# Attention loop of a transformer block: all 128x128 TensorE work of a slot moved ahead of the score tiles

### What does this kernel compute?

```python
# x, ctx: (32, 128, 128); 16 heads of 8; 8 experts, top 1
q = layernorm(x) @ Wq.T + bq ; k = ctx @ Wk.T + bk ; v = ctx @ Wv.T + bv
attn = softmax(q k^T * 8**-0.5)              # for each head, 128 x 128
x = x + (attn @ v) @ Wo.T + bo
h = layernorm(x)
e = argmax(h @ Wr + br)                      # the router, for each token
y = gelu(gelu(h @ W1[e] + b1[e]) @ W2[e] + b2[e]) @ W3[e] + b3[e]
out = x + y
```

### Which lines change?

TensorE: `normed_t`, `normed2_t`, `values`, `project`, `out_t`, `shift_t`, `heads_t`, `keys_queries` and `small` now follow `scores_t` in one stretch; `scores` and `weighted` come last, followed directly by the next slot's `scores_t`. ScalarE: `early` (the copies to `xnT`, `x2T` and `Vst`) moves from behind the four exponentials to behind the first; `heads_out` and `shift_out` move from behind the second exponential to behind the third; `late` goes ahead of `sums_out`. VectorE: `residual` goes ahead of `quotients`, and the router step 1 goes between the first and the second maximum. No operation is added or removed.

```diff
 (TensorE)
                 if seq(i):
                     scores_t(i)
+                p, v, q = pair_if(i, -4), pair_if(i, -1), pair_if(i, 7)
+                if p is not None:
+                    normed_t(p, i)
+                if q is not None:
+                    normed2_t(q, i)
+                if v is not None:
+                    values(v, i)
+                if seq(i - 4):
+                    project(i - 4)
                 if seq(i - 2):
                     out_t(i - 2)
-                if seq(i - 4):
-                    project(i - 4)
                 if seq(i + 1):
                     shift_t(i + 1)
                 if seq(i - 3):
                     heads_t(i - 3)
-                p, v, q = pair_if(i, -4), pair_if(i, -1), pair_if(i, 7)
-                (normed_t, values, normed2_t)
-                if seq(i + 2):
-                    scores(i + 2)
-                if seq(i - 1):
-                    weighted(i - 1)
                 if p is not None:
                     keys_queries(p)
                 if i == -4:
                     spin(12)
                 if i % 2:
                     small(i)
+                if seq(i + 2):
+                    scores(i + 2)
+                if seq(i - 1):
+                    weighted(i - 1)
 (ScalarE)
                 if seq(i):
                     exponentials(i, 0)
+                early(i)
+                if seq(i):
                     exponentials(i, 1)
+                    exponentials(i, 2)
                 if seq(i - 3):
                     heads_out(i - 3)
                 if seq(i + 1):
                     shift_out(i + 1)
                 if seq(i):
-                    exponentials(i, 2)
                     exponentials(i, 3)
-                early(i)
+                late(i)
                 if seq(i - 1):
                     sums_out(i - 1)
-                late(i)
 (VectorE)
+                if seq(i - 4):
+                    residual(i - 4)
                 if seq(i - 2):
                     quotients(i - 2)
+                if seq(i + 2):
+                    maxima(i + 2, 0)
                 (router step 1: places, choice)
-                if seq(i - 4):
-                    residual(i - 4)
-                for t in range(2):
-                    if seq(i + 2):
-                        maxima(i + 2, t)
+                if seq(i + 2):
+                    maxima(i + 2, 1)
```

### What does the profiler show before the change?

The page is one execution under the profiler, slowest core; times in us unless marked ns, Lnnn a source line. Parts: engine busy times, 40 slices in busy tenths (PEclk is TensorE's granted clock), DMA queues, the critical chain, the costliest instruction groups (busy, mean ns, idle before and its releaser), DMA issues.

```text
span 362.6 us, 11651 instructions
## 1 busy us (share of the span) xinstructions
PE 336.5 (93%) x3795; PEld 286.2 (79%) x3795; DVE 196.0 (54%) x632; ACT 206.5 (57%) x597; POOL 211.2 (58%) x359
## 2 busy tenths in 40 slices
PE   8769999999999999999987798999999999999980
PEld 8655777677776777776766697999999999999980
DVE  2155667787787887776855470233444334443320
ACT  1235777677677667676564201666666666666640
POOL 4875456767699798897635861144444444444431
PEclk9977999999999999999999899999999999999996
DMA  5999400000000000000110192121122211221100
GB/s 137 309 400 417 161 4 2 2 2 4 16 16 32 32 17 31 16 32 31 33 47 32 64 200 73 38 68 47 52 65 65 61 48 59 65 65 56 44 14 0
DMA packets 19161, 25.91 MB, mean 71 GB/s; under 512 B 3234, under 2 KB 14372, under 8 KB 19120
## 3 DMA queue, kind: packets, MB, share of 16 engines
q1 hardware_dynamic: 15760, 18.52, 16.0%
q0 software_dynamic: 2784, 6.32, 5.2%
q10 hardware_dynamic: 576, 0.53, 0.8%
HBM read 17.86 MB, written 7.95 MB: 71 GB/s over the span
## 4 chain that ended last, share of the span: by engine, by line
PE 75%; ACT 7%; POOL 5%; issue 4%; DMA 3%; SPq 2%; DVE 1%; POOLq 0%; ACTq 0%
PE bank L526 19%; PE bank L305 10%; PE bank L512 10%; PE bank L367 5%; PE bank L535 5%; PE bank L353 5%; PE bank L312 4%; ACT Ex L565 3%; PE bank L325 3%; PE bank L403 3%; POOL scratch L978 3%; PE bank L432 2%; PE bank L404 2%; PE bank L334 2%; PE bank L411 2%
## 5 line engine op out<-in xcount | busy, mean ns | idle before, releaser
L691 DVE TENSOR_REDUCE NM<-bank 128x4 f32<-128x512 f32 x128 | 83.6, 673 | 25.6 <-PE bank L353 25.4
L565 ACT ACTIVATE Ex<-bank 128x512 f32<-128x512 f32 x128 | 70.5, 613 | 36.3 <-PE bank L312 36.3
L1018 POOL DMA_INDIRECT out<-OUT,G x39 | 38.7, 992 | 72.6 <-DVE OUT L893 70.8
L526 PE MATMUL bank<-H,W2s 128*128 128x128 f32 x624 | 76.1, 275 | 0.0
L526 PEld LDWEIGHTS bank<-H,W2s 128*128 128x128 f32 x624 | 72.8, 192 | 0.0
L877 DVE COPY Ws<-WAll 128x774 f32 x39 | 22.0, 565 | 80.5 <-PE bank L535 79.0
L654 ACT ACTIVATE H<-bank,Ws 128x128 f32<-128x128 f32 x78 | 28.7, 367 | 44.0 <-PE bank L526 44.0
L645 ACT ACTIVATE H<-bank,Ws 128x128 f32<-128x128 f32 x156 | 44.5, 368 | 5.0 <-PE bank L512 2.4
L512 PE MATMUL bank<-GT,Ws 128*128 128x128 f32 x312 | 41.4, 276 | 1.2 <-ACT GT L636 1.2
L305 PE MATMUL bank<-Qm,Kf 32*128 32x512 f32 x256 | 39.0, 668 | 0.9 <-DVE NM L691 0.9
L512 PEld LDWEIGHTS bank<-GT,Ws 128*128 128x128 f32 x312 | 38.0, 192 | 1.7 <-ACT GT L636 1.7
(11 more groups left out here) (103 smaller groups left out, 519.7 us busy)
## 6 DMA issues: line engine op xcount, KB each, us to landing
G<-scratch SPq DMA_DIRECT2D x39, 128.5 KB, 2.1
W2All<-in_w SPq DMA_DIRECT2D x8, 512.0 KB, 10.3
WAll<-in_wa SPq DMA_DIRECT2D x8, 387.0 KB, 10.3
Rows<-in_x SPq DMA_DIRECT2D x7, 256.0 KB, 5.6
ctxs<-in_ctxT SPq DMA_DIRECT2D x7, 256.0 KB, 5.8
scratch<-PadTile SPq DMA_DIRECT2D x5, 128.5 KB, 4.9
out<-OUT,G POOLq DMA_INDIRECT x39, 2.4
scratch<-PadTile ACTq DMA_DIRECT2D x4, 128.5 KB, 4.7
```

The lines of the kernel that those rows point to most:

```text
L526: ins = mm(ps2[h][:, 0:P], W2s[:, u, f * D2 + h * P:f * D2 + (h + 1) * P], H1[:, u, f, :], start=(f == 0), stop=(f == 3))
L565: A(Ex[:, n % 2, t * 512:(t + 1) * 512], psT[t][:, :], ACT.Exp, scale=SCALE).then_inc(S["exp_done"], 1)
L691: V.tensor_reduce(NM[:, n % 2, 32 * t:32 * t + NJ], (psT[0], psT[1], psS[0], psS[1])[t][:, :].rearrange("p (a b) -> p a b", b=P), axis=AX. ...
L1018: G_.indirect_dma_start(out=out, out_offset=bass.IndirectOffsetOnAxis(ap=G[:, c % NG6, 2 * D:ROW].bitcast(I32), axis=0), in_=OUT[:, c % NU ...
```

### How long did it take before?

| what | us |
|---|---|
| profiled execution, device time | 364.41 |
| its span in the trace | 362.6 |
| TensorE matmul busy, 3795 instructions | 336.5 (93%) |
| ScalarE busy, 597 instructions | 206.5 (57%) |
| VectorE busy, 632 instructions | 196.0 (54%) |
| GpSimd busy, 359 instructions | 211.2 (58%) |
| one exponential (L565), mean of 128 | 0.613 |
| one maximum (L691), mean of 128 | 0.673 |
| `Sh` copy (L559), at 143.99 us | 0.28 |
| second router step (L750), at 143.66 us | 0.34 |
| TensorE matmul busy in 140 to 170 us, granted clock 1.00 | 29.41 |

### Did it help?

New time over old: 1.042, so slower.

The changed kernel takes 380.34 us (median of 4 runs, 379.81 to 381.2) against 364.75 us before (4 runs beside it): ratio 1.042, 95% interval 1.0387 to 1.0453. It is slower by 15.6 us. One of the four executions of the kernel in experiment 4 ran in a slower state (395.07 us at a lower granted clock) and is left out of its median.

The account below looks back on a forecast made before the run. The prediction took TensorE to bound the attention loop, with waits inside its slots. Even slots -3 us, odd slots +6, fewer changes of work -1, expert half unchanged: +2 us, 367 us, range 359 to 373.

Parts of the forecast that it names:

- Even slots gain: Even slots: the fourth score tile's 0.6 us residual wait goes; slots about 5.5 us with router step, 5.2 without; -3 us.
- The second maximum comes too late, 0.5 us: Even slots: scores start about 1.1 us nearer the next transposed scores, whose second tile needs this maximum; 0.5 us back.
- The odd slot is 1.46 + 3.15 + 1.01 = 5.6 us: Odd slots: weighted sums wait for the Sh copy, there at about 3.15 us; 0.4 us more, 16 times, +6 us.
- Fewer changes between whole-array and tiled work save 1 us: Attention loop on TensorE: fewer such switches save perhaps 0.1 us in some slots, -1 us in all.
- The way to the other side: Attention loop: copies overlap closely, maxima come in time, both slots near 5.2 us, kernel 359 us; faster by over 0.3%: 0.35.

Follow-up runs that it names:

- experiment 4: The changed kernel with keys_queries and small put back behind the weighted sums on TensorE, the other moves kept: 387.40 us, ratio 1.0635.

### Why was the prediction wrong?

The main cause of the measured outcome: on ScalarE and VectorE, the copy or the maximum that TensorE needs next came too late for the new order of TensorE, in every pair of slots and once more in the first slots. In the steady slots two chains did this side by side: ScalarE's copies to `x2T` and `Vst` stood in front of the second exponential and of the `Sh` copy (the shifts, copied out of the bank that the weighted sums write), and VectorE's maxima, with the router's logits behind them, came after score tiles that now stood at the end of the slot. Of the 15.8 us between the two profiles, 8.6 lie in slots 6 to 30 and 7.2 ahead of slot 6.

The runs that show it:

- With the order of before in the slots below 4 alone, the kernel took 373.6 us instead of 380.3; 5.1 us of the gain lay in the loop.
- With score tiles, weighted sums and projections back in their places on TensorE, and ScalarE's new order kept, a pair of slots took 12.48 us against 11.61 in the changed kernel and 10.86 before, waiting for ScalarE alone.
- With the Sh copy one exponential sooner the pair stayed at 11.62 us, and with the router's two reads ahead of the maxima it took 11.39; with both moves 11.21, and the kernel 374.1 us (378.7 and 380.8 with one of them).
- With these two moves, the order of before in the first slots, and router step 1 taken out from between the maxima, and TensorE still in the changed order from slot 4 on, it took 366.3 us and a pair 10.96.

So the whole-array work can stand in one stretch at almost no cost in the steady slots, once the other engines are fitted to it. No run changed the order of one engine alone from the kernel before.

- **"Even slots gain"**: right in its size, in part by luck. The residual's wait went, the four score tiles took 0.50 us instead of 1.10. With a router step 5.5 us were forecast; the mean over slots 10 to 24 was 5.37 (5.62 before). But the 0.5 us that the forecast gave back there, for the second maximum, is not what these slots lost: they lost 0.4 us to a wait for the router's logits, which the forecast did not have. With the router's two reads ahead of the maxima their first stretch was back from 1.87 us to 1.47.
- **"The second maximum comes too late, 0.5 us"**: mechanism and size were right, its place was wrong. The wait falls at the start of the odd slot, on top of that slot's own loss: from its start to its first whole-array matmul it took 1.97 us on average instead of 1.47.
- **"The odd slot is 1.46 + 3.15 + 1.01 = 5.6 us"**: the step that failed in the steady slots. Measured in the slot that starts at 148.10: 1.9 + 3.3 + 1.0 = 6.2. The first term took transposed scores that wait for nothing, though the forecast itself had the second maximum late. The middle term was nearly right (its parts add up to 3.10): the Sh copy ended 3.0 us behind the transposed scores, and the weighted sums started 0.25 us behind its end. The odd slot lost 1.0 us, not 0.4.
- **A wait that was not seen**: the transposes of the normalised tokens wait for the logits, 2.9 us in nine slots, since VectorE issues them behind four maxima that now end later. It ran side by side with the wait for Sh: with Sh alone made sooner, the pair stayed at 11.62 us (11.61) and the logits wait rose to 4.2 us.
- **The start was left out of the sum.** The forecast took all slots as steady ones. But 1.8 us were lost before slot 0 and 5.4 in slots 0 to 5, where TensorE waited for the first maxima and its granted clock was 0.50 once more from 32 to 40 us; before, it was 0.99 from 32 to 36. Putting the order of before back there returned 5.1 us in the loop and 6.7 in all.
- **"Fewer changes between whole-array and tiled work save 1 us"**: no run shows this term. Outside the waits for maxima, logits, Sh and residual a pair got 0.2 us shorter, but the kernel before also had a wait of about 0.2 us for Vst in the odd slot, which went.
- **The way to the other side** (both slots near 5.2 us, 359 us) assumed that copies and maxima come in time. With them moved to come nearly in time, the slots took 5.24 and 5.73 us.

The direction was as forecast, at a chance of 0.51. The sum was +2 us instead of +15.6, from a term put at nothing (the start, 5 to 7 us) and an undersized one (the pair, 0.75 us more instead of about 0.2, because the wait for the maximum was missing in the odd slot and the one for the logits in the even slot).

### What carries over to other kernels?

In a software pipeline whose engines wait for each other every slot, moving a phase on one engine moves the deadline of each product that the others make. List for each consumer that moved what must be ready, by when, and on which engine's queue it now stands last, and cost the first few slots apart from the steady ones. When a wait is removed and the time stays, look for the wait that grew: two chains of nearly equal length have to be shortened together before either shows.

### What was not expected of the hardware?

- The clock fell twice in the first slots of the changed kernel. It was granted at 0.50 (24 to 28 us), 0.93 (28 to 32) and 0.50 again (32 to 40). In the four us ahead of the second fall TensorE had matmuls for 2.84, and its longest single wait there was 0.87 us. Transposed scores took 2.77 us at the half clock against 1.47 at full clock in the same slot of the kernel before:

```profile
39.37 2.09 PE L305 MATMUL bank<-Qm,Kf 32*128 32x512 f32 x8
...
42.14 0.44 PE L397 MATMUL bank<-C,xn 128*128 128x128 f32 x2
```

- How long the half clock lasted at the start differed between orders that differed little: 6.8 us to 20.5 us over the ten profiles. It was 20.5 us in the three kernels that moved the Sh copy, the router's reads, or both, against 17.1 in the changed kernel, so a total time compares such orders less well than the length of a steady pair of slots.
- A copy's end and the start of the matmuls that waited for it lay 0.25 us apart (Sh ended at 153.02, the weighted sums started at 153.27).
